# Small-head attention: the maxima's pieces on GpSimd, the values' copy on ScalarE, and the pieces of q and k in five steps

## The edit

The five operations that cut a group's maxima into pieces go from VectorE to GpSimd, and the copy of the maxima out of PSUM goes to ScalarE, behind its second exponential of the step. The copy of the values out of PSUM goes from VectorE to ScalarE. GpSimd's five operations that cut q and k into pieces stood in one step and stand in five successive steps for batches 1 to 3; each piece's store is issued in a step of its own (1, 3 and 5 of the batch) and not all three in step 1. Counts of semaphores follow.

```diff
 
         def maxima(g):
             b, gb_ = divmod(g, SG)
-            sp.wait_ge(mcut_done.sem, mcut_done.at(6 * g + 6))
+            sp.wait_ge(mcut_done.sem, mcut_done.at(5 * g + 5))
             for c in range(PARTS):
                 sp.dma_start(qs[b % 2][M_ROW + c:M_ROW + c + 1, 4 * gb_:4 * gb_ + 4, :].rearrange("o h (i t) -> o (h i) t", i=TB), mcut[:, g % 2, c, :]).then_inc(ld_m[g % 2].sem, 16)
 
...
                 load_output_weights(core, sp, wp, d[f"{n}_W_o"], ld_w.sem)
             if k % 4 == 0 and 0 <= k // 4 - 1 < ROW_GROUPS:
                 maxima(k // 4 - 1)
+            for p in range(PARTS):
+                if (b := batch_at(k, 2 * p + 1)) is not None and b:
+                    store_cut(b, p)
             if (b := batch_at(k, 1)) is not None:
-                for p in range(PARTS):
-                    store_cut(b, p)
                 if b == 0:
+                    for p in range(PARTS):
+                        store_cut(b, p)
                     sp.wait_ge(ones_set.sem, ones_set.at(1))
                     sp.wait_ge(cut_stored.sem, cut_stored.at(16 * PARTS))
                     for heads, done in ((slice(0, SH // 2), ld_low), (slice(SH // 2, SH), ld_high)):
...
             yield
 
     def gpsimd(pool):
+        def cut_step(b, step):
+
+            if step == 0:
+                if kind == "norm":
+                    pool.wait_ge(qk_ready.sem, qk_ready.at(b + 1))
+                else:
+                    pool.wait_ge(q_kept.sem, q_kept.at(b + 1))
+                    pool.wait_ge(k_kept.sem, k_kept.at(b + 1))
+                if b:
+                    pool.wait_ge(cut_stored.sem, cut_stored.at(16 * PARTS * b))
+            else:
+                pool.wait_ge(cut_done.sem, cut_done.at(5 * b + step))
+            part, rest = cut[:, step // 2, :, :], xf if step < 2 else x1
+            if step % 2 == 0:
+                pool.tensor_copy(part, rest[:, :, :]).then_inc(cut_done.sem, 1)
+            else:
+                pool.tensor_tensor(x1[:, :, :], rest[:, :, :], part, ALU.subtract).then_inc(cut_done.sem, 1)
+
         def set_ones(par):
             rows = ks[par][:, :, :].rearrange("r h t -> r (h t)").bitcast(F32)
             pool.memset(rows, TWO_ONES).then_inc(ones_set.sem, 1)
...
                 for s in range(2):
                     last = pool.tensor_scalar(xf[:, s, :], x1[:, s, :], gb[:, 2 * s:2 * s + 1], gb[:, 2 * s + 1:2 * s + 2], ALU.mult, ALU.add)
                 last.then_inc(qk_ready.sem, 1)
-            if (b := batch_at(k, 0)) is not None:
-                if kind == "norm":
-                    pool.wait_ge(qk_ready.sem, qk_ready.at(b + 1))
-                else:
-                    pool.wait_ge(q_kept.sem, q_kept.at(b + 1))
-                    pool.wait_ge(k_kept.sem, k_kept.at(b + 1))
-                if b:
-                    pool.wait_ge(cut_stored.sem, cut_stored.at(16 * PARTS * b))
-                pool.tensor_copy(cut[:, 0, :, :], xf[:, :, :]).then_inc(cut_done.sem, 1)
-                pool.wait_ge(cut_done.sem, cut_done.at(5 * b + 1))
-                pool.tensor_tensor(x1[:, :, :], xf[:, :, :], cut[:, 0, :, :], ALU.subtract).then_inc(cut_done.sem, 1)
-                pool.wait_ge(cut_done.sem, cut_done.at(5 * b + 2))
-                pool.tensor_copy(cut[:, 1, :, :], x1[:, :, :]).then_inc(cut_done.sem, 1)
-                pool.wait_ge(cut_done.sem, cut_done.at(5 * b + 3))
-                pool.tensor_tensor(x1[:, :, :], x1[:, :, :], cut[:, 1, :, :], ALU.subtract).then_inc(cut_done.sem, 1)
-                pool.wait_ge(cut_done.sem, cut_done.at(5 * b + 4))
-                pool.tensor_copy(cut[:, 2, :, :], x1[:, :, :]).then_inc(cut_done.sem, 1)
+            if k % 4 == 0 and 0 <= k // 4 - 1 < ROW_GROUPS:
+                g = k // 4 - 1
+                mc = mcut[:, g % 2, :, :]
+                pool.wait_ge(max_kept.sem, max_kept.at(g + 1))
+                if g >= 2:
+                    pool.wait_ge(ld_m[g % 2].sem, ld_m[g % 2].at(16 * PARTS * (g // 2)))
+                for c in range(PARTS):
+                    whole = mf if c == 0 else m1
+                    if c:
+                        pool.wait_ge(mcut_done.sem, mcut_done.at(5 * g + 2 * c - 1))
+                        pool.tensor_tensor(m1[:, :], (mf if c == 1 else m1)[:, :], mc[:, c - 1, :], ALU.subtract).then_inc(mcut_done.sem, 1)
+                        pool.wait_ge(mcut_done.sem, mcut_done.at(5 * g + 2 * c))
+                    pool.tensor_copy(mc[:, c, :], whole[:, :]).then_inc(mcut_done.sem, 1)
+            for step in range(5):
+                if (b := batch_at(k, step)) is not None and b:
+                    cut_step(b, step)
+            if (b := batch_at(k, 0)) is not None and b == 0:
+                for step in range(5):
+                    cut_step(b, step)
             yield
 
     def tensor(pe):
...
                         last.then_inc(av_mm.sem, 1)
             if (g := group_at(k, 10)) is not None and g % SG == SG - 1:
                 pe.wait_ge(out_normed.sem, out_normed.at(normed_at(g, 4)))
-                pe.wait_ge(mcut_done.sem, mcut_done.at(6 * min(g + 3, ROW_GROUPS - 1) + 1))
+                pe.wait_ge(max_kept.sem, max_kept.at(min(g + 3, ROW_GROUPS - 1) + 1))
                 if g == SG - 1:
                     pe.wait_ge(ld_w.sem, ld_w.at(16 * n_ld))
                 pe.matmul(ps[:, MISC_BANK, :], wp[:, :], on, start=True, stop=True).then_inc(y_mm.sem, 1)
...
 
     def scalar(act):
         ROW = ps[:, ROW_BANK, :]
+
+        def keep_values(b):
+            act.wait_ge(v_mm.sem, v_mm.at(b + 1))
+            if b == 0:
+                act.wait_ge(prep_pool.sem, prep_pool.at(2))
+            if b >= 2:
+                act.wait_ge(av_mm.sem, av_mm.at(SG * (b - 1)))
+            act.activation(va[:, b % 2, :, :, 0:SD], ROW.rearrange("p (t h c) -> p t h c", t=TB, h=SH), ACT.Copy).then_inc(v_kept.sem, 1)
+
+        def keep_maxima(g):
+
+            act.wait_ge(mt_mm.sem, mt_mm.at(g + 1))
+            if g:
+                act.wait_ge(mcut_done.sem, mcut_done.at(5 * g))
+            act.activation(mf[:, :], ps[0:4 * TB, MISC_BANK, 0:P], ACT.Copy).then_inc(max_kept.sem, 1)
+
         def prepare(k):
 
             if (b := batch_at(k, -10)) is not None:
...
                     cols = sum(part[j][1] for j, _ in piece)
                     act.wait_ge(st_mm.sem, st_mm.at(i_ + 1))
                     act.activation(pt[:, h % RING, col:col + cols], ps[:, K_BANKS[i_ % 2], 0:cols], ACT.Exp).then_inc(exp_done.sem, 1)
+                    if n_ == 1 and k % 4 == 0 and k // 4 - 1 < ROW_GROUPS:
+                        keep_maxima(k // 4 - 1)
+            elif k % 4 == 0 and 0 <= k // 4 - 1 < ROW_GROUPS:
+                keep_maxima(k // 4 - 1)
             prepare(k)
+            if (b := batch_at(k, 11)) is not None and b >= 2:
+                keep_values(b)
+            if (b := batch_at(k, 0)) is not None and b < 2:
+                keep_values(b)
             if (l := layer_at(k, TURN_VW)) is not None:
                 act.wait_ge(vw_mm.sem, vw_mm.at(2 * l + 1))
                 act.activation(wvt[l % 2][:, 0:4, :], ps[:, 0, :].rearrange("p (k c) -> p k c", c=P), ACT.Copy).then_inc(vw_kept_act.sem, 1)
...
 
     def vector(dve):
         ROW = ps[:, ROW_BANK, :]
-
-        def keep_values(b):
-            dve.wait_ge(v_mm.sem, v_mm.at(b + 1))
-            if b == 0:
-                dve.wait_ge(prep_pool.sem, prep_pool.at(2))
-            if b >= 2:
-                dve.wait_ge(av_mm.sem, av_mm.at(SG * (b - 1)))
-            dve.tensor_copy(va[:, b % 2, :, :, 0:SD], ROW.rearrange("p (t h c) -> p t h c", t=TB, h=SH)).then_inc(v_kept.sem, 1)
 
         for k in range(FIRST, LAST):
             if kind == "latent" and k == FIRST + 3:
...
                         keys = P * (i + 1) if causal else SEQ
                         last = dve.tensor_reduce(nm[:, g % 2, h % 4, i:i + 1], ps[:, Q_BANKS[i_ % 3], col:col + keys], AX.X, ALU.max, negate=True)
                     last.then_inc(max_done.sem, 1)
-            if k % 4 == 0 and 0 <= k // 4 - 1 < ROW_GROUPS:
-                g = k // 4 - 1
-                mc = mcut[:, g % 2, :, :]
-                dve.wait_ge(mt_mm.sem, mt_mm.at(g + 1))
-                if g >= 2:
-                    dve.wait_ge(ld_m[g % 2].sem, ld_m[g % 2].at(16 * PARTS * (g // 2)))
-                dve.tensor_copy(mf[:, :], ps[0:4 * TB, MISC_BANK, 0:P]).then_inc(mcut_done.sem, 1)
-                dve.wait_ge(mcut_done.sem, mcut_done.at(6 * g + 1))
-                dve.tensor_copy(mc[:, 0, :], mf[:, :]).then_inc(mcut_done.sem, 1)
-                dve.wait_ge(mcut_done.sem, mcut_done.at(6 * g + 2))
-                dve.tensor_tensor(m1[:, :], mf[:, :], mc[:, 0, :], ALU.subtract).then_inc(mcut_done.sem, 1)
-                dve.wait_ge(mcut_done.sem, mcut_done.at(6 * g + 3))
-                dve.tensor_copy(mc[:, 1, :], m1[:, :]).then_inc(mcut_done.sem, 1)
-                dve.wait_ge(mcut_done.sem, mcut_done.at(6 * g + 4))
```

(14 more changed lines are left out.)

## The computation

```python
x = x + _L0_attn_a_ref(_layernorm(x, axis=-1), ...)   # norm: 16 heads of 8, all keys
x = x + _L0_ffn_ref(...)                              # local windows, depth 6
x = x + _L0_attn_b_ref(...)                           # latent: causal
x = x + _L0_ffn_ref(...)
x = x + _L1_attn_a_ref(...)                           # linear attention
x = x + _L1_ffn_ref(...)
x = x + _L1_attn_b_ref(...)                           # plain: causal
x = x + _L1_ffn_ref(...)
...
q = _layernorm(q, q_gamma, q_beta)                    # norm alone
k = _layernorm(k, k_gamma, k_beta)
logits = jnp.einsum('bhsd,bhtd->bhst', q, k) / (math.sqrt(Dh) * T)
att = jax.nn.softmax(logits, axis=-1)
out = jnp.einsum('bhst,bhtd->bhsd', att, v)
```

## Baseline

| | before |
|---|---|
| median of three runs | 4424.77 us |
| the runs | 4423.37 to 4428.09 us |
| the profiled execution | 4423.4 us, span 4421.6 us |
| TensorE busy | 4099.9 us (93%) |
| VectorE busy | 3431.0 us (78%) |
| ScalarE busy | 2902.9 us (66%) |
| GpSimd busy | 2305.1 us (52%) |

### One profiled run, no edit

One profiled execution on the slowest core, in us unless ns is written; L12 is line 12 of the kernel. 1 busy time (PEld: TensorE's weight loads), 2 busy tenths in 40 slices (PEclk: granted clock), 3 DMA queues, 4 the chain that ended last, 5 costly groups with the idle time before them and its releaser, 6 DMA issues. The chain is left out here.

```text
span 4421.6 us, 128540 instructions
## 1 busy us (share of the span) xinstructions
PE 4099.9 (93%) x53847; PEld 2028.2 (46%) x53847; DVE 3431.0 (78%) x5320; ACT 2902.9 (66%) x7265; POOL 2305.1 (52%) x1444
## 2 busy tenths in 40 slices
PE   5888999999999999998989999999999999988897
PEld 3222555555555554553434555555554555543442
DVE  3774888888888888885868888888888888865783
ACT  2654777777777777774546777777777777755453
POOL 3101766666666666664107666666666666631100
PEclk7987999999999999997989999999999999999898
DMA  5112000000000000001220000000000000001110
GB/s 167 48 30 63 2 2 26 3 21 7 21 7 2 21 7 2 2 2 45 67 66 7 2 21 7 21 7 2 26 2 21 7 2 2 2 10 32 44 45 10
DMA packets 68917, 97.79 MB, mean 22 GB/s; under 512 B 34472, under 2 KB 58756, under 8 KB 62340
## 3 DMA queue, kind: packets, MB, share of 16 engines
q1 hardware_dynamic: 67476, 83.28, 6.4%
q10 hardware_dynamic: 864, 6.29, 0.4%
HBM read 72.18 MB, written 16.78 MB: 20 GB/s over the span
## 5 line engine op out<-in xcount | busy, mean ns | idle before, releaser
L402 POOL TENSOR_TENSOR ra<-ra,rb 128x1024 f32<-128x1024 f32 x384 | 927.3, 2415 | 330.4 <-DVE rb L741 330.4
L416 POOL TENSOR_TENSOR qkr<-ra,inv 128x1024 f32<-128x1024 f32 x384 | 730.9, 1904 | 607.8 <-ACT inv L680 604.1
L448 PE MATMUL ps<-wvo,xs 128*32 128x512 f32 x6144 | 821.2, 606 | 72.2 <-ACT vs L602 72.2
L493 PE MATMUL ps<-wq,xs 128*128 128x512 f32 x1536 | 748.3, 610 | 6.2 <-DVE rb L741 3.5
L653 ACT ACTIVATE pr<-ps,neg 128x64 f32<-128x64 f32 x3072 | 668.1, 337 | 7.1 <-DVE neg L718 7.1
L602 ACT ACTIVATE vs<-ps 128x512 f32<-128x512 f32 x768 | 450.8, 587 | 227.2 <-PE ps L448 225.9
L515 PEld LDWEIGHTS ps<-kt,qt 64*32 64x32 f32 x24576 | 360.5, 107 | 293.8 <-issue 290.1
L718 DVE TENSOR_REDUCE neg<-ps 128x8 f32<-128x512 f32 x384 | 263.7, 687 | 279.8 <-PE ps L515 272.9
L493 PEld LDWEIGHTS ps<-wq,xs 128*128 128x128 f32 x1536 | 274.6, 191 | 431.6 <-issue 333.8
L738 DVE TENSOR_TENSOR ra<-ps,rope 128x1024 f32<-128x1024 f32 x384 | 451.7, 1176 | 24.3 <-ACT sq L627 17.3
L741 DVE TENSOR_TENSOR rb<-ps,rope 128x1024 f32<-128x1024 f32 x384 | 465.7, 1213 | 0.0
(11 more groups left out here) (253 smaller groups left out, 6246.0 us busy)
## 6 DMA issues: line engine op xcount, KB each, us to landing
wq<-in_L_ffn_Wqkv SPq DMA_DIRECT2D x12, 1024.0 KB, 5.2
wvo<-wvo_scratch SPq DMA_DIRECT2D x12, 1024.0 KB, 4.9
wvo_scratch<-pt ACTq DMA_DIRECT2D x6, 1024.0 KB, 4.0
w<-in_L_ffn_W SPq DMA_DIRECT2D x12, 341.0 KB
qs<-norm_pieces SPq DMA_DIRECT2D x9, 384.0 KB
ks<-norm_pieces SPq DMA_DIRECT2D x9, 384.0 KB
qs<-latent_pieces SPq DMA_DIRECT2D x9, 384.0 KB
ks<-latent_pieces SPq DMA_DIRECT2D x9, 384.0 KB
```

What stands on the lines that cost most here:

```text
L402: pool.tensor_tensor(ra[:, m % 2, :, :], ra[:, m % 2, :, :], rb[:, :, :], ALU.add).then_inc(sum_done.sem, 1)
L416: pool.tensor_tensor(qkr[:, m % 2, :, :].rearrange("p s (h c) -> p (s h) c", c=HD), ra[:, m % 2, :, :].rearrange("p s (h c) -> p (s h) c", ...
L448: last = pe.matmul(VP[32 * j:32 * j + 32, :], xs[:, turn % 2, v * WIN:v * WIN + WIN], wvo[l % 2][:, j, :], start=True, stop=True)
L493: last = pe.matmul(PJ[:, qk, :], xs[:, turn % 2, t * P:t * P + P], wq[l % 2][:, at:at + 512], start=True, stop=True)
```

## On the chip

Run time went down by 1.6%.

| | before | after |
|---|---|---|
| median | 4426.37 us (4 runs) | 4353.33 us (4 runs, 4349.84 to 4358.94) |
| ratio | 1 | 0.9837, 95% interval 0.982 to 0.9854 |
| profiled execution | 4423.4 us, span 4421.6 us | 4352.31 us, span 4350.3 us |
| VectorE busy | 3431.0 us | 3351.9 us |
| GpSimd busy | 2305.1 us | 2388.5 us |

A forecast was written before the change was run, and what follows sets the result against it. It took TensorE and VectorE in lockstep, held up by VectorE's block, as the bound: 58 us won, less part of ScalarE's 12 us and ramp groups, 45 us net, so 4380 us, 8 in 10 between 4350 and 4414.

The forecast's parts named there:

- the six small operations on VectorE: Small-head attentions, once in four heads: operations on the maxima, 1.57 us a group, behind which TensorE stands 1.31 us.
- 48 x 1.2 = 58 us: All three small-head attentions: about 1.2 of each group's 1.57 us counted as won, over 48 groups, before deductions.
- TensorE's clock may gain from fewer stands: TensorE in the small-head attentions: a possible gain in granted clock, counted as nothing.
- no engine is full: Small-head attentions: norm from 220 to 330 us has VectorE busy 84.93 of 110, ScalarE 61.82; latent has VectorE 89.03.
- ScalarE's new copy: One 16x128 copy a group on ScalarE, estimated 0.25 us; 48 x 0.25 = 12 us come partly back.
- groups in the ramp: Some of the 48 groups, where nothing is won; with ScalarE's copy they bring the gain to 45 us net.
- GpSimd late: GpSimd's chain delivers maxima late, some 2 us in 16 or more groups, delaying exponentials: 4440 us; slower overall 0.06.
- The values and the spread pieces: Twelve copies of values leave VectorE; cutting q and k has slack; everything added lies off the path.

## Review

### Why the prediction was right in its cause and low in its size

**The cause held.** The forecast said that the six small operations on VectorE, once in four heads, hold up TensorE's next scores, and that the change takes them off the path. With the maxima alone moved the kernel took 4350.06 us against 4425.8, which is the whole gain; with six operations of the same shapes put back on VectorE in the changed kernel it took 4438.32 us. The main cause of the measured 73 us (4426.37 to 4353.33) is therefore VectorE's block in each of the 48 groups: it made TensorE stand. In the norm attention the stand cost its own length and, behind it, TensorE's clock, each about half of the 45.4 us by an estimate from one group of either kernel. That the clock had a cost of its own is shown by a run: with the stand filled by unused matmuls and nothing taken away the kernel was 22 us faster.

**The size was low.** The forecast was 45 us less (4380, range 4350 to 4414); 73 came, 3.3 us inside the lower end of the range. Two terms of the sum were mis-sized, with opposite signs. For the 48 groups it counted 48 x 1.2 = 58 us, and the three stretches lost 59.7. That these agree is luck: the 16 groups of the norm attention were counted at 19 us and its stretch lost 45.4, the 32 causal ones at 38 us and their stretches lost 14.3.

- "TensorE's clock may gain from fewer stands; I count nothing for it." This is the step that failed. The profile before had a granted clock of 0.86 in norm. There TensorE stood for 1.2 to 4.0 us behind VectorE's block in fourteen of fifteen groups, and in eleven of these the clock fell to 1.2 GHz; a group with a dip lasted 17.26 us and one without 14.32. In the changed kernel the clock is 0.97 and the stretch between the first and the last copy of the maxima lost 45.4 us. An undisturbed group takes 12.88 us there, so by an estimate 15 x (14.32 - 12.88) = 21.6 us are the shorter block and 23.8 us the clock. Six matmuls put into the norm attention's stand of the unchanged kernel, with VectorE's work untouched, made it 22 us faster (4403.78 us) with a clock of 0.93; the same matmuls two heads later made it 9.7 us slower with a clock of 0.84.
- About 1.2 us were counted as won in each of the 48 groups. That was read in the norm attention and carried to the causal ones. In norm it was 1.44. In latent the ninth group, undisturbed in both kernels, took 10.46 us before (2190.56 to 2201.02) and 9.98 after (2136.11 to 2146.09), 0.5 us apart, and the whole stretch lost 2.8 us; plain lost 11.5 us, with its clock up from 0.95 to 0.97. The forecast set out from "no engine is full", but TensorE, which it left out of the count, was busy 103.53 of 110 us in the latent stretch that it read, and is busy 162.39 of the whole 173.60: little of VectorE's relief could reach the end there.

**ScalarE's new copy** was priced at 0.25 us and took 0.249. The forecast took 12 us off for it, and 1 more for groups in the ramp. No run shows that cost: in the changed kernel's group of 12.88 us TensorE's profile has no idle stretch over 0.1 us, so the copy holds nothing up there; for the other groups it can't be told apart.

**GpSimd late** was the way named to 4440 us. It did not come: the five operations take 2.0 us, three heads before their first reader, and the norm attention has GpSimd busy 49.68 of 214.5 us.

**The values and the spread pieces** were held to be off the path, and they are: with these two parts alone the kernel took 4426.92 us, ratio 1.0003 (0.9993 to 1.0013). GpSimd's operations have no reason to keep apart only because they stand in five steps, since GpSimd goes through its steps without waiting for the other engines' steps; only the wait for the next maxima, before the fifth, divides them.

**Left open:** 11.6 of the 71.3 us between the two profiled spans lie outside the three stretches: 2.0 ahead of norm's first copy, 4.0 between norm and latent, 4.5 between latent and plain, 1.1 at the end. Each attention's sixteenth block falls into these parts, as it stands behind the last copy; what else does, no run here shows.

### What to carry to other kernels

Where an attention moves TensorE and VectorE in lockstep over a few PSUM banks, look for the small operations that stand between two reductions: 1.57 us once in four heads cost 73 us over 48 groups. Read the granted clock in stretches of a few microseconds beside the stands: where it falls behind each stand, count what an undisturbed group saves by the shorter block, and the dip beside it (here 1.4 and 2.9 us). What a stand is worth differs between attentions that share the code; read one undisturbed group of each. Where the stand can't be removed, independent matmuls that fill exactly the stand may pay (22 us here), and beside it they cost.

### What the runs showed of the hardware

- In the norm attention of the kernel before, TensorE stood for 1.2 to 4.0 us behind VectorE's block in fourteen of fifteen groups, and in eleven of these the granted clock fell to 0.5 for several microseconds, at the end of the stand or up to 1.4 us behind it (0.57 over each of two stretches of 4 us behind the stand that ends at 314.56). In the kernel after VectorE makes TensorE stand for 0.84 us at most there, and the clock fell in none of the fifteen, nor behind three stands of 1.3 us for ScalarE. Not each stand is followed by a dip in the kernel before either: the group from 296.70 us has the block and no dip.
- VectorE's small operations can grow when GpSimd works beside them. The multiplication of the outputs (128x128, two tiles of SBUF in) never took more than 294 ns in the kernel before. In the kernel after, by line:

```profile
L1512 DVE TENSOR_TENSOR out<-out,rd x48: 291/293/1379, 144.9 to 4326.0; 128x128 f32<-128x128 f32 x48
```

  The 1.37 us case, at 222.36 us, overlaps GpSimd's cast of 1024 columns. The Trainium skill, page "GPSIMD Engine Reference", section "Key points", says that GpSimd shares its SBUF interfaces with VectorE, and that VectorE's instructions with two SBUF inputs, or in a 2-port perf mode, contend with it. The multiplication, with two inputs, agrees. A cast from f32 to bf16, with one input, grew as well: with six unused operations on VectorE beside GpSimd's pieces its median was 380 ns, against 215 in the kernel before. No row here tells whether it ran in such a mode.
